# First pair's projections spread over its attention tiles, with x's first block in four transfers and V's bias moved

**Profiler page.** The page is one execution under the profiler, slowest core; times in us unless marked ns, Lnnn a source line. Parts: engine busy times, 40 slices in busy tenths (PEclk is TensorE's granted clock), DMA queues, the critical chain, the costliest instruction groups (busy, mean ns, idle before and its releaser), DMA issues.

```text
span 1258.0 us, 26836 instructions; the slowest of 8 cores (1248.3 to 1258.0 us)
## 1 busy us (share of the span) xinstructions
PE 1199.9 (95%) x10240; PEld 648.2 (52%) x10240; DVE 414.9 (33%) x880; ACT 627.4 (50%) x727; POOL 111.1 (9%) x154
## 2 busy tenths in 40 slices
PE   3999999999999999999989999999999999999997
PEld 2655675556656566565545444444444444444443
DVE  1333242332423324233255665111123321111233
ACT  0038888888888888888887644111110111111000
POOL 3000000000000000001011223211100011110000
PEclk9999999999999999999999999999999999999999
DMA  9960110101001010031051135896421145452011
GB/s 145 157 103 2 18 18 3 18 2 19 2 2 18 2 18 2 2 69 36 2 101 52 51 84 100 134 171 113 70 51 51 56 78 84 69 83 34 17 51 68
DMA packets 31626, 67.87 MB, mean 54 GB/s; under 512 B 3216, under 2 KB 11408, under 8 KB 30608
## 3 DMA queue, kind: packets, MB, share of 16 engines
q0 software_dynamic: 26032, 48.24, 24.9%
q1 hardware_dynamic: 5472, 17.90, 4.3%
HBM read 105.98 MB, written 8.39 MB: 91 GB/s over the span
## 4 chain that ended last, share of the span: by engine, by line
PE 84%; DMA 5%; ACT 4%; issue 4%; DVE 2%; POOL 1%; ACTq 0%; DVEq 0%; POOLq 0%; SPq 0%
PE ps_u L526 13%; PE ps_s L585 12%; PE ps_s L591 12%; PE ps_s L541 12%; PE ps_o L565 9%; PE ps_u L486 9%; PE ps_u L470 9%; ACT PT L631 4%; PE ps_u L477 4%; PE ps_u L499 3%; DMA xT<-x 2%; DMA wub<-wu 2%; DVE x L742 0%; DVE y L691 0%; PE ps_u L510 0%
## 5 line engine op out<-in xcount | busy, mean ns | idle before, releaser
L631 ACT ACTIVATE PT<-ps_s 128x1024 bf16<-128x1024 f32 x544 | 525.6, 1022 | 96.3 <-PE ps_s L541 94.2
L541 PE MATMUL ps_s<-Q2T,K2T 64*128 64x512 bf16 (+3 forms) x1280 | 198.0, 351 | 19.1 <-ACT PT L631 15.9
L565 PEld LDWEIGHTS ps_o<-V,PT 128*128 128x128 bf16 x4352 | 169.3, 98 | 48.4 <-issue 12.2
L585 PE MATMUL ps_s<-x1T,wgb 128*128 128x512 bf16 x768 | 182.4, 380 | 2.5 <-DMA wub<-wu 2.5
L565 PE MATMUL ps_o<-V,PT 128*128 128x65 bf16 x4352 | 181.1, 194 | 3.2 <-DVE PT L731 2.3
L591 PE MATMUL ps_s<-x1T,wub 128*128 128x512 bf16 x768 | 182.2, 380 | 0.0
L644 ACT ACTIVATE gs<-ps_s 128x512 bf16<-128x512 f32 x96 | 57.3, 597 | 244.5 <-PE ps_s L585 244.4
L526 PE MATMUL ps_u<-wd_sb,hT 128*128 128x512 bf16 x768 | 166.1, 379 | 2.2 <-DVE hT L752 2.2
L470 PE MATMUL ps_u<-xT,wk_sb 128*128 128x512 bf16 x512 | 135.2, 389 | 21.3 <-DMA xT<-x 21.3
L752 DVE TENSOR_TENSOR hT<-ps_s,gs 128x512 bf16<-128x512 f32 x96 | 66.4, 691 | 243.7 <-PE ps_s L591 237.8
L486 PE MATMUL ps_u<-wv_sb,xT 128*128 128x256 bf16 x1024 | 129.2, 275 | 0.0
(11 more groups left out here) (39 smaller groups left out, 508.9 us busy)
## 6 DMA issues: line engine op xcount, KB each, us to landing
wgb<-wg POOLq DMA_DIRECT2D x48, 256.0 KB, 4.1
wub<-wu POOLq DMA_DIRECT2D x48, 256.0 KB, 4.9
xT<-x POOLq DMA_DIRECT2D x8, 1024.0 KB, 41.2
xq_sb<-xq SPq DMA_DIRECT2D x16, 512.0 KB, 3.7
y<-y SPq DMA_DIRECT2D x16, 512.0 KB, 2.6
wd_sb<-wd POOLq DMA_DIRECT2D x6, 1024.0 KB, 19.4
wk_sb<-wk POOLq DMA_DIRECT2D x8, 256.0 KB, 4.7
wv_sb<-wv POOLq DMA_DIRECT2D x4, 512.0 KB, 11.7
```

The costliest lines, as they stand in the source:

```text
L541: inst = pe.matmul(ps_s[g % 2][:, h, c0:c0 + n], K2T[r, p % 2, kc * 128:(kc + 1) * 128], Q2T[r, p % 2, (t + 1) * 512 - n:(t + 1) * 512], s ...
L565: inst = pe.matmul(ps_o[qt // 2][:, qt % 2, h, :], PT[:, g % NSLOT, h, c0 + 128 * i:c0 + 128 * i + 128], V2[:, (p // 2) % 2, kc, 2 * (p % ...
L585: inst = pe.matmul(bank[:, 0, :], wgb[:, i % 4, ec, :], x1T[:, ec, q1:q1 + 512], start=(ec == 0), stop=(ec == NEC - 1))
L631: act.activation(PT[:, no % NSLOT], ps_s[no % 2][:], AF.Exp, scale=SCALE).then_inc(sem_exp, 1)
```

**Starting point.**

- time, median of 3 runs: 1258.56 us (1258.42 to 1258.62)
- time of the profiled execution: 1259.53 us
- its span on the slowest core: 1258.0 us (cores 1248.3 to 1258.0)
- TensorE busy (PE): 1199.9 us, 95%
- ScalarE busy (ACT): 627.4 us, 50%
- VectorE busy (DVE): 414.9 us, 33%
- x in, per block: 1024.0 KB as landed, 8 blocks
- V's weights in, per group: 512.0 KB as landed, 4 groups
- Wk or Wq in, per pair: 256.0 KB as landed

**Reference program.**

```python
Q = einsum('bse,hed->bhsd', x, Wq) + bq      # 16 heads of 64
K = einsum('bse,hed->bhsd', x, Wk) + bk
V = einsum('bse,hed->bhsd', x, Wv) + bv
w = softmax(where(causal, Q @ K.T / 8, -inf))
x = layernorm(x + (w @ V) @ Wo + bo)
h = silu(x @ Wg.T / 127) * (x @ Wu.T / 127)  # int weights, 3072 hidden
x = layernorm(x + (h @ Wd.T) / 127)
```

**Change tried.** Only seven units of the first pair stay ahead of the first tile; its other 25 units are shared out over its tiles 0 to 37, and all later units are sorted by the tile that needs them and spread evenly over tiles 38 to 479 (before, each pair had its own list). The first block of x comes in four transfers, each with a semaphore, and the first unit waits for them one by one. The second weight block of V is issued after all of x, and not ahead of the third block. V's bias is no longer added when V leaves PSUM, but to the transposed rows of the finished block, where it is one number per partition: each row of weights sums to 1 after the division. The waits for constants and presets go to where they are first needed.

```diff
     def _first_units(self):
-        for i in range(8):
-            self._unit('K', 0, i)
-            self._unit('V', 0, 2 * i)
-            self._unit('V', 0, 2 * i + 1)
-            if i % 2:
-                self._unit('Q', 0, i // 2)
-            if 1 <= i <= 4:
-                self._unit('V', 1, i - 1)
+        for u in (('K', 0, 0), ('V', 0, 0), ('V', 0, 1), ('K', 0, 1), ('Q', 0, 0), ('V', 0, 2), ('V', 0, 3)):
+            self._unit(*u)
...
-        beside = [(0, 66, kq(1) + v(1, 4, 10)), (66, 134, v(1, 10, 16) + kq(2)),
-                  (134, 202, kq(3) + v(2, 0, 6)), (202, 270, v(2, 6, 12) + kq(4)),
-                  (270, 338, v(2, 12, 16) + kq(5) + v(3, 0, 3)), (338, 406, v(3, 3, 9) + kq(6)),
-                  (406, 476, v(3, 9, 16) + kq(7)), (476, 486, []), (486, 544, rows(range(7)))]
...
+        for first, last, units in [
+                (0, 2, [('K', 0, 2), ('V', 0, 4)]), (2, 4, [('V', 0, 5), ('K', 0, 3), ('Q', 0, 1)]),
+                (4, 6, [('V', 0, 6), ('V', 0, 7)]),
+                (6, 18, [('K', 0, 4), ('V', 0, 8), ('V', 0, 9), ('K', 0, 5), ('Q', 0, 2), ('V', 0, 10), ('V', 0, 11)]),
+                (18, 38, [('K', 0, 6), ('V', 0, 12), ('V', 0, 13), ('K', 0, 7), ('Q', 0, 3), ('V', 0, 14), ('V', 0, 15)])]:
+            self._spread(out, [(0, last, u) for u in units], range(first, last, 2))
+
+        units = []
+        for p in range(1, NPAIR):
+            for t in range(4):
+                for u in (('K', p, 2 * t), ('K', p, 2 * t + 1), ('Q', p, t)):
+                    units.append((68 * (p - 1), self.block_tiles[4 * p + t][0] // 2 * 2, u))
+        for a in range(1, 4):
+            for i in range(16):
+                units.append((68 * (2 * a - 2) + 2 if a > 1 else 0,
+                              self.block_tiles[8 * a + i // 4][0] // 2 * 2 + 2, ('V', a, i)))
+        self._spread(out, sorted(units, key=lambda x: x[1]), range(38, 480, 2))
+        self._spread(out, [], range(480, 486, 2))
+        self._spread(out, [(0, 544, u) for u in rows(range(7))], range(486, 544, 2))
...
+    def _spread(self, out, units, steps):
+        left = sum(self.SIZE[x[2][0]] for x in units)
+        now, done = None, 0
+        for i, g in enumerate(steps):
+            here = out[g] = []
+            room = -(-left // (len(steps) - i))
+            while room > 0 and (now or units):
+                if not now:
+                    may = [x for x in units if x[0] <= g]
+                    if not may:
                         break
+                    now = may[0]
+                    units.remove(now)
+                size = self.SIZE[now[2][0]]
+                share = min(room, size - done) if size >= 8 else size
+                here.append((now[2], done, done + share))
+                done += share
+                left -= share
+                room -= share
+                if done < size:
+                    break
...
             pool.dma_start(wk_sb[:, 0], d['wk'][0]).then_inc(sem_wk[0], 16)
-            load_x(0)
+            for i in range(4):
+                ecs = slice(2 * i, 2 * i + 2)
+                pool.dma_start(xT[:, ecs, 0:512], d['x'][0][:, ecs, :]).then_inc(sem_x0[i], 16)
+            load_v(0)
+            load_x(1)
+            pool.dma_start(wq_sb[:, 0], d['wq'][0]).then_inc(sem_wq[0], 16)
+            load_x(2)
             pool.memset(eps_sb[:], EPS).then_inc(sem_preset, 1)
             for a in range(2):
                 pool.memset(V2[:, a, :, :, 64:65], 1.0).then_inc(sem_preset, 1)
-            load_v(0)
-            load_x(1)
-            load_v(1)
-            pool.dma_start(wq_sb[:, 0], d['wq'][0]).then_inc(sem_wq[0], 16)
-            for b in range(2, 8):
+            for b in range(3, 8):
                 load_x(b)
             load_qk(1)
+            load_v(1)
+            load_qk(2)
             load_v(2)
-            load_qk(2)
...
                 else:
-                    bias = bv_sb[:, a * 256:(a + 1) * 256].rearrange("p (h f) -> p h f", f=64)
-                    dve.tensor_add(V2[:, a % 2, 2 * i:2 * i + 2, :, 0:64],
-                                   ps[:].rearrange("p (c h f) -> p c h f", c=2, f=64),
-                                   bias.unsqueeze(1).broadcast_to([128, 2, 4, 64])).then_inc(sem_ev, 1)
+                    dve.tensor_copy(V2[:, a % 2, 2 * i:2 * i + 2, :, 0:64],
+                                    ps[:].rearrange("p (c h f) -> p c h f", c=2, f=64)
+                                    ).then_inc(sem_ev, 1)
...
                         p, t = plan.blocks[unit[1]]
-                        dve.tensor_copy(o_allT[:, p, t * 512:(t + 1) * 512],
-                                        ps[:].bitcast(BF16)[:, 0:512]).then_inc(sem_ev, 1)
+                        dve.tensor_scalar(o_allT[:, p, t * 512:(t + 1) * 512],
+                                          ps[:].bitcast(BF16)[:, 0:512], bv_sb[:, p:p + 1], None,
+                                          ALU.add).then_inc(sem_ev, 1)
```

More of the change, by code:

```diff
@@ L58, in __init__ @@
         self.dve = []
+        self.next_out = 0
         self.masked = {}
@@ L141, in _shares @@
     def _shares(self):
[L143 to L148, removed]
         def rows(qts):
@@ L157, in rows @@
             return out
-        beside = [(0, 66, kq(1) + v(1, 4, 10)), (66, 134, v(1, 10, 16) + kq(2)),
-                  (134, 202, kq(3) + v(2, 0, 6)), (202, 270, v(2, 6, 12) + kq(4)),
-                  (270, 338, v(2, 12, 16) + kq(5) + v(3, 0, 3)), (338, 406, v(3, 3, 9) + kq(6)),
-                  (406, 476, v(3, 9, 16) + kq(7)), (476, 486, []), (486, 544, rows(range(7)))]
         out = {}
[L164 to L179, removed]
-                        break
[L181 to L192, removed]
@@ L193, in _shares @@
-        assert block == 31
-        return out
+        for first, last, units in [
[4 rows of a table added]
+            self._spread(out, [(0, last, u) for u in units], range(first, last, 2))
[8 more added lines that the diff above has]
+                              self.block_tiles[8 * a + i // 4][0] // 2 * 2 + 2, ('V', a, i)))
@@ new lines, in _shares @@
+        self._spread(out, sorted(units, key=lambda x: x[1]), range(38, 480, 2))
+        self._spread(out, [], range(480, 486, 2))
+        self._spread(out, [(0, 544, u) for u in rows(range(7))], range(486, 544, 2))
+        assert self.next_out == 31
+        return out
+    def _spread(self, out, units, steps):
[8 more added lines that the diff above has]
+                    if not may:
+                        break
+                    now = may[0]
[8 more added lines that the diff above has]
+                    break
+                assert g < now[1], (g, now)
+                now, done = None, 0
+                if self._out_ready(g):
+                    here.append((('O', self.next_out), 0, 1))
+                    self.next_out += 1
+                    break
+            if not here and self._out_ready(g):
+                here.append((('O', self.next_out), 0, 1))
+                self.next_out += 1
+        assert not units and not now
@@ L196, in _waves, with _out_ready @@
+    def _out_ready(self, g):
+        return self.next_out < 31 and (self.block_tiles[self.next_out][-1] + 1) // 2 * 2 + 4 <= g
     def _waves(self, *ws):
@@ L261, in build @@
         ('bq', (128, NPAIR), F32), ('bk', (128, NPAIR), F32),
-        ('bo', (128, EMB), F32), ('bv', (128, EMB), F32),
+        ('bo', (128, EMB), F32), ('bv', (128, NPAIR), F32),
         ('wg', (NHC, 128, NEC, 128), I32), ('wu', (NHC, 128, NEC, 128), I32),
@@ L295, in build @@
     o_nat = place('o_nat', 192, [128, 2, 4, 128], BF16)
-    bv_sb = place('bv_sb', 198, [128, EMB], F32)
     gs = place('gs', 198, [128, 2, 512], BF16)
@@ L301, in build @@
     rec = place('rec', 206.5, [128, 2, 2, 2], F32)
+    bv_sb = place('bv_sb', 206.65625, [128, NPAIR], F32)
     bq_sb = place('bq_sb', 206.6875, [128, NPAIR], F32)
@@ L331, in build @@
     sem_preset = sem('sem_preset')
-    sem_xin = [sem(f'sem_xin{i}') for i in range(8)]
+    sem_x0 = [sem(f'sem_x0{i}') for i in range(4)]
+    sem_xin = [None] + [sem(f'sem_xin{i}') for i in range(1, 8)]
     sem_wk = [sem(f'sem_wk{i}') for i in range(2)]
@@ L466, in project @@
                         pe.wait_ge(sem_wk[a % 2], 16 * (a // 2 + 1))
-                        if a == 0:
+                        if a == 0 and i:
                             pe.wait_ge(sem_xin[i], 16)
                     for ec in range(first, last):
+                        if a == 0 and i == 0 and ec % 2 == 0:
+                            pe.wait_ge(sem_x0[ec // 2], 16)
                         inst = pe.matmul(ps[:], wk_sb[:, a % 2, ec, :],
@@ L504, in block_out @@
             def block_out(b, ps):
+                if b == 0:
+                    pe.wait_ge(sem_const, 16 * len(consts))
                 for i in range(2):
@@ L549, in products @@
                 b = plan.block_of[g]
+                if g == 0:
+                    pe.wait_ge(sem_preset, 3)
```

(4 more changed lines are left out.)

**After the run.** New time over old: 0.9889, so faster.

The changed kernel takes 1244.9 us (median of 4 runs, 1243.89 to 1245.73) beside 1258.59 us for the kernel before: a ratio of 0.9889, with a 95% interval of 0.9872 to 0.9906, or 13.7 us less. The forecast was 1249, with a range of 1242 to 1257. Executions in which one die ran at a lower granted clock are left out of all times and ratios here.

A forecast was written before the change was run, and what follows sets the result against it. The prediction took TensorE as the bound, waiting for x at the start and briefly for ScalarE in attention. Its sum was 1258.6 - 1.4 (start) - 8 (attention) = 1249.2 us, predicted as 1249, range 1242 to 1257.

The forecast's parts named there:

- The start: Before attention, TensorE waits for x: about 23.5 us lost before, 22.1 us after the new transfer order, 1.4 us gained.
- moving 25 units is no gain by itself: About 43 us of TensorE work moves from before attention into it but stays on TensorE; only idle time can go.
- ScalarE is not the limit on average: In attention, 89 exponentials keep ScalarE busy 85.35 us in 100 us, while TensorE is busy 97.40 us.
- The visible waits of 14.2 us: In attention, TensorE's recorded waits for ScalarE, 14.2 us in 40 short pieces.
- The term for attention: In attention, 8 of TensorE's 14.2 us of waits for ScalarE go; waits at block boundaries stay.
- The argument that each step takes more matmuls: In attention, units per two-tile step rise from 4.3 to 4.8 matmuls, about 0.1 us; steps without units fall five to three.
- The landings: At the start, x's third block should land near 34.3 us and its fourth near 40.6, at 6.3 us per MB.
- the forecast's way to a slower kernel: x's fourth block lands near 46 us, start loses 26 us, block-boundary waits stay: 1261 us; chance of slower 0.09.
- the four transfers of the first block gain nothing: At the start, splitting x's first block gains nothing, as TensorE then waits for the second block.
- not below 1242: Lower bound on the whole kernel's time: at most about 16 us can go.
- the moved bias costs nothing: On VectorE, adding V's bias at its new place costs nothing that shows.

**Why the prediction was right, and where its sum was not.**

The main cause: attention before the change was held back for about 50 us by its hand-over with ScalarE (scores go to it, exponentials come back), most of it inside what the profile calls busy, and the projections that moved into attention filled part of that time. With each exponential cut to half its columns, the kernel before went from 1261.0 to 1210.3 us and the changed one to 1212.0 us, so without ScalarE's limit the change gains nothing: attention then becomes 49.2 us longer for the moved units. Busy and idle time at the score matmuls were 217.1 us before and 204.2 us after, 12.9 us less, and 166.9 us in both kernels with the halved exponentials. In time, the 25 moved units are 43.3 us of work at the rate ahead of attention, and attention became 35.0 us longer for them: 8.3 us gained there, and 11.8 us (31.5 longer) in a run in which a stall that the change brought is taken away. The start gave 5.0 us.

- Direction and range held: 1249 us forecast (1242 to 1257), 1244.9 us measured.
- That moving 25 units is no gain by itself, and only idle time can go, was half right. With the first pair's units put back ahead of the first tile, and the new transfers kept, the ratio to the kernel before was 0.9991: without the move there is no gain. What the move filled was idle time of TensorE, but most of it was not recorded as idle.
- "ScalarE is not the limit on average", from 85.35 us busy in 100, was the step that failed. A step of two tiles with four matmuls of projection took 2.21 us, in which ScalarE was busy with two exponentials for 1.94 us and for about 0.27 us waited for the next scores. With halved exponentials the same step took 2.01 us. The visible waits of 14.2 us were a fraction of the real ones, since most lay inside the busy time of the scores. The Trainium skill, Trainium Kernel Development and Optimization, section Performance Expectations, calls matmul busy time "a bad metric for how close a kernel is to roofline, because matmuls are pipelined"; this trace agrees (198.0 us busy for scores that take 165.7 when nothing holds them).
- The term for attention, 8 of the 14.2 us of visible waits, is close to the 8.3 us measured, but that is luck: 11.8 us were gained, and 3.4 us given back at a place that the forecast didn't see. The argument that each step takes more matmuls pointed the right way (4.8 forecast; with tiles 0 to 37, which that number leaves out, it is 5.1): the fifth costs 0.14 to 0.16 us in a step (2.21 to 2.35 or 2.37) and 0.22 us where ScalarE is out of the way (2.01 to 2.23).
- The start was under-sized: 1.4 us forecast, 5.0 us measured (first scores at 32.1 us instead of 80.4, with 43.3 us of work less ahead of them). The landings were forecast well (third and fourth blocks at 34.3 and 40.6 us; TensorE went on with them at 33.51 and 40.45), so the forecast's way to a slower kernel, a fourth block near 46 us, did not come about. The way was another: the forecast counted the wait for x's third block, and what V's second block of weights had held up for the new order of units was the weights of Q. With V's second block put back, TensorE waited 2.5 to 4.0 us for Q's weights, the first scores came at 37.0 us, which is all of the 5.0 us, and the ratio was 0.9913. TensorE's clock had a small part at most: in the profiled execution of the kernel before, the granted clock dipped ahead of the first scores on four of the eight cores (0.95 over the first 34 us on two, 0.88 from 34 to 48 us on two); the other four had their first scores at 79.8 us, where all eight average 80.4.
- That the four transfers of the first block gain nothing held: with one transfer the ratio was 0.9888. The reason given, that TensorE waits for the second block in any case, holds on five of the eight cores; on the slowest it doesn't wait, because its matmuls of V had taken 6.36 us after a wait for V's weights, where 3.66 is usual.
- Not foreseen: 3.4 us were given back. The even spread completed V's last unit ten tiles later, which put two additions on GpSimd (2.34 us each) beside masks on VectorE, and these stood still. With the additions released some tiles later the ratio was 0.985 (0.9835 to 0.9865), which would be 1240 us beside a kernel that took 1258.6. So "not below 1242" failed as well, since that bound was taken from visible idle time.

Together, by stages: 5.0 us at the start and 8.3 us in attention, less 0.4 us behind it, is 12.9 us on the average core, beside 13.7 us on the slowest. Two parts of the change were not tried alone. That the moved bias costs nothing was read from the rows: V's eviction takes 692 ns with the addition and 693 ns without, and the 32 copies of transposed rows went from 413 to 475 ns, 2 us of VectorE in all. And V's bias now comes in as 4 KB instead of 512 KB, beside the first block of x; with that block in one transfer as before, TensorE began at 15.7 us and not at 17.0 (averages of the cores), and whether the smaller transfer is the reason stays open.

**What to carry to other kernels.**

Where TensorE and another engine hand tiles to each other, take neither engine's busy share as proof that it is or isn't the limit: compare the period of a step with the time in which TensorE issues it, or halve the partner's work once and see. Work for TensorE that can be moved into such a loop costs there only what it adds to the period. When a schedule is shifted, look at what its semaphores release on other engines, and whether that now meets something else.

**What the runs showed of the hardware.**

- VectorE's masks, with both inputs in SBUF, stood still beside a GpSimd addition of 128x1024 f32 (2.34 us): 2.51 us for two masks that took 0.36 us when the additions came later. An eviction from PSUM took its usual 0.74 us in the middle of it. The Trainium skill, SBUF — State Buffer, section Who interferes with whom, says that a VectorE instruction with two SBUF inputs contends with a GpSimd instruction that reads SBUF; this trace agrees.
- Exponentials of 128x1024 take 1022 ns and of 128x512 595 ns, so halving the columns leaves 58% of the time.
